# A vision tower: values in three float32r passes over full-width tiles, half evictions across partitions, and a new order of the step

### What does this kernel compute?

```python
h = einsum('bsk,ek->bse', patches, w) + b          # 64 x 196 x 128
z = layernorm(h)
q, k, v = z @ Wq.T, z @ Wk.T, z @ Wv.T             # 8 heads of 64
scores = einsum('qbhd,kbhd->qkbh', q, k) / 8       # q and k run over the 64 images, b over the 196 places
prob = softmax(where(causal, -1e6, scores), axis=1)
h = h + einsum('qkbh,kbhd->qbhd', prob, v).reshape(64, 196, 512) @ Wo.T
z = layernorm(h)
h = h + sum over experts of weight[image, expert] * (gelu(z @ W1 + b1) @ W2 + b2)
```

### Which lines change?

`vo` is split into a float32r high part and a float32r rest, as the key weights are already. The values of a tile are made for both places at once: for each half `q` of the heads three passes (high x high, high x rest, rest x high) over all 128 tokens, summed in a bank of 128 partitions. As a bank now holds both places of one half of the heads, and `vw` wants both halves of the heads of one place, each bank is emptied by two ACT evictions of 64 partitions, one of which moves between the partition halves. The tiles use four banks in place of two. The step's order changes: TensorE makes both scores and both mixes first, and then all values, the second tile's first; ACT makes the first exponent, then all eight evictions, then z and x, and then the second exponent; VectorE masks both tiles before the norms; GpSimd alternates shift and divide. The space of the raw weights is given to `vw`.

```diff
@@ -174,16 +174,20 @@
         xbuf = sb("xbuf", [P, 2, CHANNELS * PATCH, HALF_W * PATCH], at=one)
         patch = sb("patch", [P, 2, CHANNELS * PATCH, PATCH], at=one)
         tw_raw = sb("tw_raw", [P, K_PATCH], at=one)
-        wq_raw = sb("wq_raw", [P, PAIRS, D], at=one)
-        wk_raw = sb("wk_raw", [P, PAIRS, D], at=one)
-        wv_raw = sb("wv_raw", [P, PAIRS, D], at=one)
-        wo_raw = sb("wo_raw", [P, HEADS * DH], at=one)
+        raw = ExitStack()
+        wq_raw = sb("wq_raw", [P, PAIRS, D], at=raw)
+        wk_raw = sb("wk_raw", [P, PAIRS, D], at=raw)
+        wv_raw = sb("wv_raw", [P, PAIRS, D], at=raw)
+        wo_raw = sb("wo_raw", [P, HEADS * DH], at=raw)
+        raw.close()
+        vw = sb("vw", [P, 2, 2, PAIRS, D], at=one)
         woT = sb("woT", [P, PAIRS, D], at=one)
         tok_bias = sb("tok_bias", [P, D], at=one)
         twT = sb("twT", [P, KT, D], at=one)
         qk_hi = sb("qk_hi", [P, 2, PAIRS, D], F32R, at=one)
         qk_lo = sb("qk_lo", [P, 2, PAIRS, D], F32R, at=one)
-        vo = sb("vo", [P, 2, PAIRS, D], at=one)
+        vo_hi = sb("vo_hi", [P, 2, PAIRS, D], F32R, at=one)
+        vo_lo = sb("vo_lo", [P, 2, PAIRS, D], F32R, at=one)
         mask = sb("mask", [P, HEADS, IMAGES], at=one)
         xT = sb("xT", [P, 2, KT, P], at=one)
         h0 = sb("h0", [P, HALF_W, D], at=one)
@@ -192,7 +196,6 @@
         zT_hi = sb("zT_hi", [P, 2, P], F32R, at=one)
         zT_lo = sb("zT_lo", [P, 2, P], F32R, at=one)
         kq = sb("kq", [P, HEADS, 2, P], at=one)
-        vw = sb("vw", [P, 2, 2, PAIRS, D], at=one)
         sm = sb("sm", [P, 2, HEADS, IMAGES], at=one)
         pe_ = sb("pe_", [P, 2, HEADS, IMAGES], at=one)
         pT = sb("pT", [P, 2, PAIRS, P], at=one)
@@ -239,6 +242,7 @@
         xT_ps = bank[0:2]
         wide = bank[2:4]
         kq_ps = bank[0:4]
+        vw_ps = [bank[2:4], bank[0:2]]
         s_ps, t_ps, y_ps, h_ps = bank[4:8]
 
 
@@ -478,10 +482,9 @@
 
             def step(n):
                 if n.real():
-                    shift(n, 0)
-                    shift(n, 1)
-                    divide(n, 0)
-                    divide(n, 1)
+                    for e in range(2):
+                        shift(n, e)
+                        divide(n, e)
             steps(pool, step)
 
 
@@ -531,6 +534,10 @@
                 act.wait_ge(prep_pe, 4 + q)
                 act.activation(qk_hi[:, q, :, :], bank[4 + q][:, :].rearrange("p (k e) -> p k e", e=D),
                                ACT.Copy, scale=DH ** -0.5).then_inc(prep_hi, 1)
+            for q in range(2):
+                act.wait_ge(prep_pe, 6 + q)
+                act.activation(vo_hi[:, q, :, :], bank[6 + q][:, :].rearrange("p (t f) -> p t f", f=D),
+                               ACT.Copy).then_inc(prep_hi, 1)
 
             def guess_rstd(n):
 
@@ -546,12 +553,15 @@
                 act.activation(xT[:, e, 3 * h:3 * h + 3, :], xT_ps[h][:, 0:3 * P].rearrange("p (k t) -> p k t", t=P),
                                ACT.Copy).then_inc(xT_done, 1)
 
-            def take_vw(n, e, a):
-                act.wait_ge(vw_ready, n.count(4, 2 * e + a + 1))
-                if a == 0:
+            def take_vw(n, e, q):
+
+                act.wait_ge(vw_ready, n.count(4, (q + 3) if e == 0 else (q + 1)))
+                if q == 0:
                     until(act, pv_ready, n.count(2, e - 1))
-                act.activation(vw[:, e, a, :, :], wide[a][:, :].rearrange("p (t f) -> p t f", f=D),
-                               ACT.Copy).then_inc(vw_done, 1)
+                for a in range(2):
+                    act.activation(vw[q * IMAGES:(q + 1) * IMAGES, e, a, :, :],
+                                   vw_ps[e][q][a * IMAGES:(a + 1) * IMAGES, :].rearrange("p (t f) -> p t f", f=D),
+                                   ACT.Copy).then_inc(vw_done, 1)
 
             def take_kq(m, i):
 
@@ -591,21 +601,20 @@
                     take_x(emb, 0, 0)
                     take_x(emb, 0, 1)
                 if n.real():
-                    take_vw(n, 0, 0)
                     exponent(n, 0)
-                    take_vw(n, 0, 1)
-                    take_vw(n, 1, 0)
-                    exponent(n, 1)
-                    take_vw(n, 1, 1)
+                    for e in (1, 0):
+                        for q in range(2):
+                            take_vw(n, e, q)
                 if key.real():
                     take_z(key)
-                if last.real():
-                    take_z2(last)
                 if emb.real():
                     take_x(emb, 1, 0)
                     take_x(emb, 1, 1)
                 if n.real():
+                    exponent(n, 1)
                     take_p(n, 0)
+                if last.real():
+                    take_z2(last)
                 if key.real():
                     for i in range(PAIRS):
                         take_kq(key, i)
@@ -729,6 +738,8 @@
                 until(pe, xT_done, m.count(4, 2 * e + h - 1))
                 if e == 0:
                     until(pe, kq_done, m.count(4, h - 7))
+                elif m.plus(-2).real():
+                    pe.wait_ge(vw_done, m.count(8, 2 * h - 14))
                 for k in range(3):
                     row = (3 * h + k) * ROWS8
                     mm = pe.transpose(xT_ps[h][:, k * P:(k + 1) * P],
@@ -766,24 +777,24 @@
 
                 if i == 0:
                     pe.wait_ge(zT_lo_done, m.count(1, 1))
-                if i >= 2:
-                    until(pe, vw_done, m.count(4, i - 3))
+                if m.plus(-1).real():
+                    pe.wait_ge(vw_done, m.count(8, 2 * i - 6))
                 for q in range(2):
                     mm = mm3(kq_ps[i][:, q * 2 * P:(q + 1) * 2 * P], qk_hi[:, q, i, :], qk_lo[:, q, i, :],
                              zT_hi[:, :, :].rearrange("p a t -> p (a t)"), zT_lo[:, :, :].rearrange("p a t -> p (a t)"),
                              True, True)
                 mm.then_inc(kq_ready, 1)
 
-            def values(n, e, a):
+            def values(n, e, q):
 
                 if e == 0:
-                    pe.wait_ge(kq_done, n.count(4, a + 3))
-                else:
-                    pe.wait_ge(vw_done, n.count(4, a + 1))
-                lhs = zT[:, e, a * IMAGES:(a + 1) * IMAGES]
-                for q in range(2):
-                    mm = pe.matmul(wide[a][q * IMAGES:(q + 1) * IMAGES, :], lhs, vo[:, q, :, :], start=True, stop=True)
-                mm.then_inc(vw_ready, 1)
+                    pe.wait_ge(kq_done, n.count(4, q + 3))
+                elif n.plus(2).real():
+                    pe.wait_ge(xT_done, n.count(4, q + 9))
+                o, vo = vw_ps[e][q], (vo_hi[:, q, :, :], vo_lo[:, q, :, :])
+                pe.matmul(o[:, :], zT_hi[:, e, :], vo[0], start=True, stop=False)
+                pe.matmul(o[:, :], zT_hi[:, e, :], vo[1], start=False, stop=False)
+                pe.matmul(o[:, :], zT_lo[:, e, :], vo[0], start=False, stop=True).then_inc(vw_ready, 1)
 
             def scores(n, e):
                 pe.wait_ge(kq_done, n.count(4, 4))
@@ -806,8 +817,8 @@
             def mix(m, e):
 
                 pe.wait_ge(pT_done, m.count(2, e + 1))
-                pe.wait_ge(vw_done, m.count(4, 2 * e + 2))
                 if e == 0:
+                    pe.wait_ge(vw_done, m.count(8, 8))
                     until(pe, h1_done, m.count(2, 0))
                 for t in range(PAIRS):
                     for a in range(2):
@@ -823,9 +834,10 @@
                         scores(n, e)
                     if prev.real():
                         mix(prev, e)
-                    if n.real():
-                        values(n, e, 0)
-                        values(n, e, 1)
+                if n.real():
+                    for e in (1, 0):
+                        for q in range(2):
+                            values(n, e, q)
                 turn_both(n)
                 if emb.real():
                     turn_x(emb, 1, 0)
@@ -847,7 +859,7 @@
 
 
             pe.wait_ge(mlp_w_in, MLP_DMAS * 16)
-            pe.wait_ge(vw_done, 2 * TILES)
+            pe.wait_ge(vw_done, 8 * DUOS)
             pe.transpose(bank[3][:, 0:FT], b1_rows[:, :], ident[0:FT, 0:FT])
             pe.transpose(bank[3][:, 64:64 + PARTS], router_sb[:, :], ident[0:PARTS, 0:PARTS]).then_inc(prep_pe, 1)
 
@@ -960,8 +972,9 @@
                                          scalar=DH ** -0.5, in1=qk_hi[:, q, :, :].bitcast(F32), op0=ALU.mult,
                                          op1=ALU.subtract).then_inc(prep_ev, 1)
             for q in range(2):
-                dve.wait_ge(prep_pe, 6 + q)
-                dve.tensor_copy(vo[:, q, :, :], bank[6 + q][:, :].rearrange("p (t f) -> p t f", f=D)).then_inc(prep_ev, 1)
+                dve.wait_ge(prep_hi, 3 + q)
+                dve.tensor_tensor(vo_lo[:, q, :, :], bank[6 + q][:, :].rearrange("p (t f) -> p t f", f=D),
+                                  vo_hi[:, q, :, :].bitcast(F32), ALU.subtract).then_inc(prep_ev, 1)
```

(22 more changed lines are left out.)

### What did one profiled run look like?

How to read it: one execution, slowest core, us unless ns; L and a number is a source line. 1 busy time by engine, 2 the same in 40 slices (tenths; PEclk the granted TensorE clock), 3 DMA queues, 4 the chain that set the end, 5 groups by cost and what they waited for, 6 DMA issues and landing times.

```text
span 1118.8 us, 23658 instructions
## 1 busy us (share of the span) xinstructions
PE 1075.0 (96%) x7935; PEld 860.9 (77%) x7935; DVE 787.5 (70%) x2227; ACT 722.9 (65%) x1573; POOL 232.1 (21%) x255
## 2 busy tenths in 40 slices
PE   3899999999999999999999999999599999999998
PEld 2677777777777777777777777776389999999997
DVE  1566676766677666766667777777668888888887
ACT  1456666666656666565666666666378888888886
POOL 2122233222232222322222322222300000000000
PEclk9999999999999999999999999999789999999999
DMA  9760706062515332451426061000001111111111
GB/s 177 150 105 11 110 12 107 8 108 40 80 29 91 59 56 48 72 83 32 77 42 106 15 97 19 11 11 10 25 15 45 44 44 43 43 43 43 43 44 47
DMA packets 114622, 62.77 MB, mean 56 GB/s; under 512 B 90939, under 2 KB 114264, under 8 KB 114520
## 3 DMA queue, kind: packets, MB, share of 16 engines
q1 hardware_dynamic: 114232, 60.98, 30.1%
q10 hardware_dynamic: 288, 0.46, 0.2%
HBM read 48.58 MB, written 12.85 MB: 55 GB/s over the span
## 4 chain that ended last, share of the span: by engine, by line
PE 93%; DVE 3%; SPq 1%; DMA 1%; ACT 1%; POOL 0%; issue 0%; DVEq 0%; ACTq 0%
PE bank L785 14%; PE bank L745 12%; PE bank L697 11%; PE bank L695 11%; PE bank L696 11%; PE bank L796 8%; PE bank L815 7%; PE bank L734 6%; PE bank L912 4%; PE bank L803 4%; PE bank L757 2%; PE bank L926 1%; SPq L289 1%; DMA xbuf<-in_x 1%; PE bank L762 1%; DVE newt L976 0%
## 5 line engine op out<-in xcount | busy, mean ns | idle before, releaser
L468 POOL TENSOR_TENSOR sm<-sm,smax 128x512 f32<-128x512 f32 x98 | 102.1, 1042 | 526.4 <-DVE smax L1019 526.4
L553 ACT ACTIVATE vw<-bank 128x512 f32<-128x512 f32 x196 | 115.1, 588 | 147.6 <-PE bank L785 147.6
L785 PE MATMUL bank<-vo,zT 128*64 128x512 f32 x784 | 185.1, 592 | 0.4 <-ACT vw L553 0.4
L646 ACT ACTIVATE g<-bank,b_col 128x392 f32<-128x392 f32 x256 | 150.5, 588 | 53.6 <-PE bank L697 44.2
L561 ACT ACTIVATE kq<-bank 128x512 f32<-128x512 f32 x196 | 117.2, 598 | 95.3 <-PE bank L697 77.4
L1016 DVE TENSOR_TENSOR sm<-bank,mask 128x512 f32<-128x512 f32 x98 | 67.5, 688 | 134.0 <-PE bank L796 133.9
L745 PE MATMUL bank<-twT,xT 128*128 128x128 f32 x1176 | 152.0, 280 | 0.3 <-ACT xT L546 0.3
L1192 DVE TENSOR_TENSOR g_lo<-g,g_hi 128x392 fp32r<-128x392 f32 x192 | 108.6, 566 | 54.0 <-ACT g_hi L654 51.2
L745 PEld LDWEIGHTS bank<-twT,xT 128*128 128x128 f32 x1176 | 140.7, 194 | 2.0 <-ACT xT L546 0.5
L815 PEld LDWEIGHTS bank<-vw,pT 128*64 128x64 f32 x1568 | 92.2, 137 | 55.0 <-issue 54.4
L475 POOL TENSOR_TENSOR pe_<-pe_,sinv 128x512 f32<-128x512 f32 x98 | 105.5, 1077 | 53.4 <-DVE sinv L1025 53.4
(11 more groups left out here) (135 smaller groups left out, 2137.6 us busy)
## 6 DMA issues: line engine op xcount, KB each, us to landing
xbuf<-in_x SPq DMA_DIRECT2D x84, 448.0 KB, 10.1
h_dram<-h SPq DMA_DIRECT2D x98, 64.0 KB, 2.1
h_in<-h_dram SPq DMA_DIRECT2D x64, 98.0 KB
out<-o_sb SPq DMA_DIRECT2D x64, 98.0 KB
w_raw<-in_L_ffn_W SPq DMA_DIRECT2D x2, 511.5 KB
w_raw<-in_L_ffn_W SPq DMA_DIRECT2D x2, 448.0 KB
tw_raw<-in_L_tok_w ACTq DMA_DIRECT2D x1, 384.0 KB, 3.7
wq_raw<-in_L_attn_Wq SPq DMA_DIRECT2D x1, 256.0 KB, 4.4
```

Of the source, the lines that this page charges most:

```text
L553: act.activation(vw[:, e, a, :, :], wide[a][:, :].rearrange("p (t f) -> p t f", f=D), ACT.Copy).then_inc(vw_done, 1)
L646: act.activation(g[:, ring(j, s, halves, 4), :], bank[ring(j, s, halves, 3)][:, 0:PT], ACT.Gelu, bias=b1_col[:, t:t + 1]).then_inc(gelu_do ...
L785: mm = pe.matmul(wide[a][q * IMAGES:(q + 1) * IMAGES, :], lhs, vo[:, q, :, :], start=True, stop=True)
```

### What were the times without the change?

| | before |
|---|---|
| time, median of 3 runs | 1120.87 us |
| profiled execution: its time / its span | 1120.5 us / 1118.8 us |
| TensorE (PE) busy | 1075.0 us, 96% of the span |
| VectorE (DVE) busy | 787.5 us, 70% |
| ScalarE (ACT) busy | 722.9 us, 65% |
| GpSimd (POOL) busy | 232.1 us, 21% |
| mean granted clock of TensorE, of full speed | 0.988 |
| chain that ended last, share on PE | 93% |

### What was predicted before the run?

TensorE was taken to bound the 49 attention steps: about 0.64 us saved per step, less 0.1 to 0.2 us for two waits, left some 0.5 us, 25 us in all; about 1 us once for operands; 1096 us predicted, between 1085 and 1114.

### Faster or slower?

The edit cost 4.3% of the run time.

The kernel became slower: 1168.64 us (median of 4 runs, 1168.26 to 1169.37) against 1120.78 us in the same comparison, ratio 1.0429, 95% interval 1.0411 to 1.0447. The mean granted clock was 0.988 in both profiled executions, and 1.00 in both between 400 and 560 us, among the steps of the attention part; so the clock is not what changed.

What follows compares the result with a forecast made beforehand.

Steps and rivals of the forecast that it cites:

- the term of the sum for the evictions: ScalarE, each attention step: eight half evictions at 0.48 us from start to start, 3.84 us together.
- just in time: Second projection: x ready 5.7 us after the first value matmul, TensorE there after 5.8 us.
- The way to be slower: Half evictions at 0.6 us or more, mask handoff stalling 0.3 us: TensorE waits about 1 us per step; near 1138 us.
- The gain on TensorE: Value products, each attention step: twelve matmuls, about 2.8 us, replace 3.44 us; about 0.64 us less, 31 us in 49 steps.
- The mask between the two scores: Second scores wait for the first mask, which ends about when the mixing ends; costs up to 0.1 us.

### Why was the prediction wrong?

The forecast was 1096 us; the kernel takes 1168.64 us.

**Main cause.** In each step TensorE stands still for 1.12 us in front of the second projection of the patches x, until ScalarE has copied the x that it needs, and those copies come behind eight half evictions of the values (copies of 64 partitions from a PSUM bank to `vw`), 4.91 us in a row. A step lasts 16.37 us in place of 15.44 us, and 0.93 us in 49 steps is 46 us of the 48 us lost. With each bank emptied whole instead, by four instructions in place of eight, which leaves out the move between partition halves, and everything else unchanged, the step fell from 16.37 to 14.98 us and the kernel took 1096.6 us. With all eight half evictions kept and only the copies of z and x moved ahead of the last four, it took 1107.0 us. So the loss needs both: evictions that take long, and x behind them.

**The step that failed** is the term of the sum for the evictions: eight at 0.48 us, 3.84 us. It put x there 5.7 us after the first value matmul, just before TensorE at 5.8 us. TensorE arrived as forecast, 5.84 us after that matmul (424.99 on the chain to 430.83, where its 1.12 us of idle time begin). The first eviction started 0.93 us after it, for which 0.9 us had been put. But the eight took 4.93 us up to the copy of z behind them, 0.62 us each and 1.09 us more than the sum had; z and x took 1.10 us, 0.15 us more. So the second projection began 6.96 us after (431.95). The pitch of 0.48 us was taken from a whole eviction followed by a whole instruction, both starting at partition 0. Each half eviction reads from another start partition than the one before, 0 to 64 or back, and then the overlap of about 0.1 us is lost. That was shown by two runs: half evictions that stay in their own partitions but still alternate took the same time, 1168.6 us; with six of eight starting where the instruction before did, the first two were 0.49 us apart and the eight took 4.14 us. The Trainium skill, "ScalarE: Activation LUTs", under "What ACT_TABLE_LOAD costs", says that back-to-back activations overlap by about 93 ns; this case's whole evictions agree (0.58 us long, 0.48 us apart), its alternating halves do not.

**The margin.** The forecast had x ready 0.1 us before it was needed and called that just in time. With so thin a margin every error in the eviction time above 0.1 us becomes a wait in each of 49 steps; the range up to 1114 us left 18 us above the forecast, 0.37 us per step in all.

**The way to be slower** was named with its mechanism, evictions at 0.6 us and a wait of about 1 us per step, but priced at 1138 us. Against the run with whole evictions the wait and the refill behind it cost 1.39 us per step (1.12 us of wait, and 1.60 us in place of 1.34 us for the projection that follows). And the gain that it was set against was smaller than the 0.64 us assumed: without the wait a step lasts 14.98 us against 15.44 us before, 0.46 us less.

**The gain on TensorE** was there. Twelve passes of 0.23 us each, with 0.19 us more for the first one behind the mixing, take 2.96 us on the chain of the run with whole evictions (407.16 to 410.12 us), where the four products took 3.44 us. The forecast was 2.8 us, so 0.48 us of the 0.64 us were gained here.

**The mask between the two scores** was expected to end about when the mixing ends, and allowed up to 0.1 us. TensorE hardly waits there: 0.01 us lies between the mixing and the second scores on the chain. But the second scores themselves took 1.08 us on the chain in place of 0.86 us, some 0.2 us and twice the allowance, small beside the main cause. They now follow the mixing and no longer the values; whether that or the handoff of the mask makes them longer was not tested. Two other pieces won as much back: with whole evictions the turning behind the values took 0.22 us in place of 0.37 us, and the second projection 1.34 us in place of 1.41 us. So it is in part luck that the kernel with whole evictions comes out at the 1096 us of the forecast.

### What carries over to other kernels?

When instructions on an engine off the critical path double, count not only its busy share but the time from the first of them to the result that the bound engine asks for next; ScalarE was busy for only 73% of the span here and still held up TensorE by 1.12 us in nearly every step. A list order that puts first what is needed soonest can win most of what less work would win: moving the copies of z and x won 61.6 us here (1168.6 to 1107.0), and halving the number of evictions 72.0 us (1168.6 to 1096.6). A pitch between two instructions should be taken from a pair whose start partitions follow each other in the same way as in the pair that it is to stand for; here that decided, and not the width.

### What did the runs show of the hardware?

On ScalarE, copies of 512 float32 elements per partition from PSUM, each 0.58 to 0.60 us long, start 0.48 to 0.50 us apart where the start partition stays, with 64 partitions as with 128, but 0.60 to 0.62 us apart where it changes between 0 and 64. A change of the input's start in the bank is enough: the two evictions of one bank in the kernel after write to the same partitions of `vw`, and start 0.61 to 0.62 us apart. A copy of 64 partitions costs as much time as one of 128: 592 ns against 588 ns. Moving between partition halves costs nothing beside a straight copy where both alternate (1168.61 us for the kernel with straight copies, 1168.64 us with half of them crossing). The Trainium skill, "VectorE: DVE Perf Modes", under "Two Vector instructions with no wait between them", says of VectorE that an instruction whose input or output starts in another group of 32 partitions than the last one in that memory starts only when all earlier ones have ended; these runs show the same pattern on ScalarE for the input's start. The output's start was never changed alone, so whether that is enough too was not shown.
